# First layer: the attention probabilities' high and low halves, formed for one score bank at a time

### What does this kernel compute?

```python
scores = jnp.einsum('bhid,bhjd->bhij', q, k) / np.sqrt(HD)
scores = jnp.where(causal[None, None], scores, -jnp.inf)
attn = jax.nn.softmax(scores, axis=-1)
out = jnp.einsum('bhij,bhjd->bhid', attn, v)
```

### Which lines change?

The high part is formed in three operations, each over one bank's columns and each waiting only for that bank's exponential, and the low part likewise. The semaphores `p_hi` and `p_lo` now count three for each head. Nothing else is altered.

```diff
+BANKCOLS = ((0, T), (T, 2 * T), (2 * T, PTW))
...
         def probs_hi(eng, h):
-            eng.wait_ge(exp_done, 3 * h + 3)
             if h >= 2:
                 eng.wait_ge(av_mm, h - 1)
-            if h < P_HI_ON_ACT:
-                ins = eng.activation(pT[:, h % 2, 0, :], ex[:, h % 2, :], ACT.Copy)
-            else:
-                ins = eng.tensor_copy(pT[:, h % 2, 0, :], ex[:, h % 2, :])
-            ins.then_inc(p_hi, 1)
+            for b, (c0, c1) in enumerate(BANKCOLS):
+                eng.wait_ge(exp_done, 3 * h + b + 1)
+                if h < P_HI_ON_ACT:
+                    ins = eng.activation(pT[:, h % 2, 0, c0:c1], ex[:, h % 2, c0:c1], ACT.Copy)
+                else:
+                    ins = eng.tensor_copy(pT[:, h % 2, 0, c0:c1], ex[:, h % 2, c0:c1])
+                ins.then_inc(p_hi, 1)
...
                     if 0 <= h < H0:
-                        pool.wait_ge(p_hi, h + 1)
-                        pool.wait_ge(exp_done, 3 * h + 3)
-                        pool.tensor_tensor(pT[:, h % 2, 1, :], ex[:, h % 2, :], pT[:, h % 2, 0, :],
-                                           ALU.subtract).then_inc(p_lo, 1)
+                        for b, (c0, c1) in enumerate(BANKCOLS):
+                            pool.wait_ge(p_hi, 3 * h + b + 1)
+                            pool.wait_ge(exp_done, 3 * h + b + 1)
+                            pool.tensor_tensor(pT[:, h % 2, 1, c0:c1], ex[:, h % 2, c0:c1], pT[:, h % 2, 0, c0:c1],
+                                               ALU.subtract).then_inc(p_lo, 1)
...
-                    pe.wait_ge(p_lo, h + 1)
+                    pe.wait_ge(p_lo, 3 * h + 3)
...
-                            act.wait_ge(p_lo, h - 1)
-                        for b, (c0, c1) in enumerate(((0, T), (T, 2 * T), (2 * T, PTW))):
+                            act.wait_ge(p_lo, 3 * (h - 1))
+                        for b, (c0, c1) in enumerate(BANKCOLS):
```

### Where does the old version spend its time?

The page is one execution under the profiler, slowest core; times in us unless marked ns, Lnnn a source line. Parts: engine busy times, 40 slices in busy tenths (PEclk is TensorE's granted clock), DMA queues, the critical chain, the costliest instruction groups (busy, mean ns, idle before and its releaser), DMA issues. The chain is left out here.

```text
span 375.3 us, 7353 instructions; the slowest of 8 cores (368.8 to 375.3 us)
## 1 busy us (share of the span) xinstructions
PE 316.1 (84%) x2767; PEld 210.6 (56%) x2767; DVE 298.4 (80%) x641; ACT 210.6 (56%) x368; POOL 192.2 (51%) x116
## 2 busy tenths in 40 slices
PE   5935469898699979999788998898999869997994
PEld 1421125455254445555357876676878767775883
DVE  5597956999999856788888789899988944869654
ACT  3653375595666766644476675555876715443221
POOL 6346448477558555722447456254577543756000
PEclk9975559999899999999999999899999989998999
DMA  8757750000002111300413321113243440550000
GB/s 200 201 148 235 174 219 2 2 3 0 2 1 70 44 59 58 114 2 0 110 42 112 100 72 57 59 58 104 83 167 86 111 139 13 176 169 16 0 2 28
DMA packets 15919, 30.36 MB, mean 81 GB/s; under 512 B 2137, under 2 KB 11227, under 8 KB 15884
## 3 DMA queue, kind: packets, MB, share of 16 engines
q1 hardware_dynamic: 15884, 29.89, 26.8%
HBM read 28.02 MB, written 1.84 MB: 80 GB/s over the span
## 5 line engine op out<-in xcount | busy, mean ns | idle before, releaser
L86 PE MATMUL bank<-s_xT,b_wffn 128*128 128x512 f16 x192 | 49.8, 401 | 4.8 <-DVE b_g L990 4.8
L1253 POOL TENSOR_TENSOR a_pn<-a_ex,a_pn 128x768 f16<-128x768 f32 x16 | 26.4, 1649 | 49.8 <-DVE a_pn L1536 49.8
L539 POOL TENSOR_TENSOR b_pT<-b_ex,b_pT 128x1280 f16<-128x1280 f32 x16 | 43.0, 2687 | 16.2 <-ACT b_pT L389 16.2
L1135 POOL TENSOR_TENSOR s_w<-s_stage_pieces,s_w 128x1600 f16<-128x1600 f32 (+2 forms) x13 | 39.6, 3045 | 17.3 <-ACT s_w L1126 16.8
L802 ACT ACTIVATE b_ex<-bank 128x512 f32<-128x512 f32 (+1 forms) x48 | 21.8, 526 | 29.1 <-PE bank L599 26.9
L86 PE MATMUL bank<-s_xo,s_w 128*128 128x256 f16 x300 | 36.7, 279 | 0.0
L377 POOL TENSOR_TENSOR b_hT<-b_gp,b_hT 128x512 f16<-128x512 f32 x15 | 21.6, 1441 | 28.7 <-ACT b_hT L808 28.7
L86 PEld LDWEIGHTS bank<-s_xo,s_w 128*128 128x128 f16 x300 | 30.0, 101 | 4.6 <-issue 0.4
L86 PEld LDWEIGHTS bank<-s_xT,b_wffn 128*128 128x128 f16 x192 | 17.6, 102 | 25.1 <-DVE b_g L990 5.7
L891 DVE CUSTOM_DVE_ANT_0 b_masked<-bank,b_causal 128x512 bf16<-128x512 f32 (+1 forms) x64 | 27.2, 484 | 3.4 <-PE bank L569 3.4
L569 PE MATMUL bank<-b_ks,b_qs 48*128 48x512 f16 (+1 forms) x64 | 16.8, 376 | 12.9 <-DMA b_ks<-qk_stacks 8.5
(11 more groups left out here) (229 smaller groups left out, 785.9 us busy)
## 6 DMA issues: line engine op xcount, KB each, us to landing
s_stage_pieces<-in_w SPq DMA_DIRECT2D x8, 800.0 KB, 4.4
fp_codes<-in_codes SPq DMA_DIRECT2D x6, 512.0 KB, 8.5
fp_scales<-in_scales SPq DMA_DIRECT2D x6, 512.0 KB, 10.7
s_stage_pieces<-in_w SPq DMA_DIRECT2D x4, 768.0 KB, 5.3
b_stage<-in_wqk SPq DMA_DIRECT2D x4, 512.0 KB, 4.3
s_stage_pieces<-in_wo SPq DMA_DIRECT2D x4, 512.0 KB, 3.7
s_stage_pieces<-in_wqk SPq DMA_DIRECT2D x4, 512.0 KB, 3.9
qk_stacks<-b_raw SPq DMA_DIRECT2D x12, 128.0 KB
```

The source lines that it names most:

```text
L86: mm = pe.matmul(out, lhs[c][a], rhs[c][b], start=start and c == 0 and i == 0, stop=stop and c == n - 1 and i == 2, skip_group_check=True)
L539: pool.tensor_tensor(pT[:, h % 2, 1, :], ex[:, h % 2, :], pT[:, h % 2, 0, :], ALU.subtract).then_inc(p_lo, 1)
L1135: eng.tensor_tensor(lo, full, hi, ALU.subtract).then_inc(self.lo_done, 1)
L1253: pool.tensor_tensor(pn[:, n % 2, 1, :], ex[:, n % 2, :], pn[:, n % 2, 0, :], ALU.subtract).then_inc(pn_lo, 1)
```

### How fast was the old version?

| | |
|---|---|
| median time | 376.99 us |
| profiled execution, its own time | 377.01 us |
| span of its slowest core | 375.3 us (cores 368.8 to 375.3) |
| TensorE busy | 316.1 us, 84% |
| VectorE busy | 298.4 us, 80% |
| ScalarE busy | 210.6 us, 56% |
| GpSimd busy | 192.2 us, 51% |
| granted TensorE clock by core | 0.930 to 0.940 |
| low part of the probabilities, GpSimd | 16 operations, 43.0 us, 2687 ns mean |
| high part on ScalarE / on VectorE | 12 operations, median 1290 ns / 4 operations, median 824 ns |

### Faster or slower?

Slower: a run takes 0.95% more time than it did.

The changed kernel takes 380.05 us (median), the kernel before 376.63 us in the same comparison; the ratio is 1.0095, 95% interval 1.0058 to 1.0132, or 2.2 to 5.0 us. One run before and two after lie above 400 us and count as disturbed; the ratio leaves such runs out.

A forecast was written before the change was run, and what follows sets the result against it. VectorE was taken as the tight engine of the first layer's head loop, busy 19.53 of 20.00 us. Of 1.0 to 1.4 us saved there, perhaps a third reaches the end: 376.6 us, between 375.3 and 378.0.

The forecast's parts named there:

- the exchange between VectorE and GpSimd in heads 12 to 15: Heads 12 to 15: pieces let GpSimd's hidden low part, stretched from 1.21 to 1.61 us, in sooner; VectorE's later pieces wait.
- the strongest way to the other side: Heads 12 to 15: in two or three steps cast pieces wait 1.2 us each, delaying the gate's chain; 378.0 us, slower 0.25.
- The likeliest case: Whole kernel: within 0.2% of the time before, chance 0.42; the expected time was 376.6 us.
- The rival: Heads 12 to 15: remaining VectorE pieces wait 1.2 us each for GpSimd in two or three steps; 378.0 us, slower 0.25.
- GpSimd's low part: First layer's loop: three pieces take about 3.2 us, 0.6 us more, but start some 0.7 us sooner, ending about when before.
- The gain on VectorE in heads 0 to 11: First layer's loop: shorter waits behind GpSimd's subtraction save 1.0 to 1.4 us on VectorE, perhaps a third reaching the end.
- two others: Two other VectorE waits in the first layer's loop, each expected to shorten by 0.1 to 0.3 us.
- The operation named, on 16 columns: Tiny VectorE operation, 1.49 us where it met GpSimd's 1280-column subtraction, 0.23 us elsewhere; 0.9 us gain counted there.
- ScalarE's three copies: High part, heads 0 to 11: three copies cost about 0.1 us more per head, mostly ahead of a tanh with slack.

### Why the prediction of 376.6 us, likeliest unchanged, was wrong

**The main cause.** The change costs time because VectorE's cast of heads 12 to 15, once one operation of 0.82 us, became three between which GpSimd's instructions get in. A piece that meets one lasts until that GpSimd instruction has ended: the three together took 1.05, 1.91, 2.89 and 1.91 us in the four heads. From head 12's first exponential to head 15's cast the time rose from 19.55 to 22.4 us, nearly all of it between the casts of heads 14 and 15. With that cast alone put back to one operation the kernel took 377.03 us beside 377.70 us before, ratio 1.000 (0.997 to 1.003), against 1.0095 (1.0058 to 1.0132) for the change, 380.05 beside 376.63 us. With all pieces kept and GpSimd's hidden low part held back until the third was done, it took 376.92 us, ratio 0.998 (0.9943 to 1.0017).

**The step that failed: how the exchange between VectorE and GpSimd in heads 12 to 15 was weighed.** The prediction saw it, as the strongest way to the other side: pieces that "wait 1.2 us each for GpSimd" in two or three steps, at 378.0 us. It happened in three of the four heads, in head 14 twice: in heads 13 and 14 with the hidden low part, in heads 14 and 15 with the first piece of the probabilities' low part. The likeliest case treated it as about balanced, since pieces let the hidden low part in sooner. In the trace the exchange is unequal: GpSimd's hidden low part gained 0.4 us in head 14 (1.22 instead of 1.61 us) and nothing in head 13 (1.43 us both times), VectorE lost about 1.0 us at each of four meetings, and the extra cast time over the four heads is 7.76 - 3.30 = 4.5 us. Slack took up part of that, all of head 13's; head 14's 2.1 us reached the end of the step. Weighed at its measured lengths it belonged in the sum and not beside it.

**The rival was too small as well.** Three terms lacked. First, GpSimd takes up the first low piece as soon as the high part's first piece is there, so a cast piece can wait for that too, as in heads 14 and 15. Second, the shifted steps made another pair meet: in head 15's step VectorE's product that unpacks a weight chunk began together with GpSimd's hidden low part and took 2.21 us instead of 1.21. With GpSimd's low part whole and only VectorE's cast in pieces it took 1.22 us, and the step from head 14's cast to head 15's was 6.7 us instead of the 8.6 us of the change, half of that difference by this product and half by head 14's cast, which met one GpSimd instruction less. Third, after head 15's casts TensorE stood idle for 3.06 us, its clock was at half for 3.4 us on all eight cores, and its next six matmuls took 1.92 us instead of 1.46. From the last of these casts to the last of the gate's first products the median rose from 5.7 to 7.1 us. In the two kernels without loss TensorE never stood so long there (1.07 us) and its clock did not fall.

**The gain on VectorE in heads 0 to 11 was right in kind and roughly in size.** Forecast: shorter waits behind the subtraction, 1.0 to 1.4 us on VectorE, a third of it at the end. The terms as given (0.9 us, and 0.1 to 0.3 us at each of two others) add up to 1.1 to 1.5 us. The stretch up to head 12's cast became 1.2 us shorter, but 0.7 us of this is only the cast's earlier start; up to head 12's exponentials it is 0.5 us. The operation named, on 16 columns, went from 1.49 to 0.69 us, but the next one rose from 0.17 to 0.59, since it now met the next piece: 0.4 us were saved there and not 0.9. How much of the 0.5 us is due to this and how much to where the clock happened to fall was not separated; with the cast in one piece and the same pieces on the other engines it was 0.5 us too.

**ScalarE's three copies** were called nearly free, 0.1 us more per head, and they were, at 0.2 us: three took 1.47 us together, one 1.29. With all of them in, and all of GpSimd's, the kernel was even with the one before.

**GpSimd's low part** was forecast 0.6 us longer per head, off the path. It was 0.3 us longer back to back (2.91 instead of 2.62 us), and in the changed kernel off the path, where TensorE waited for the gate instead. In the last head it was on the path as soon as the cast was whole: there the three pieces took 3.88 us, because VectorE's weight product got in and the last piece took 1.66 us instead of 0.67, and TensorE waited 1.07 us. The kernel with only this part in pieces took 380.39 us beside 377.70, ratio 1.0079 (1.0030 to 1.0127). The last step is 1.2 us of that; another 1.9 us lies ahead of head 12's cast, some 1.1 us of it by TensorE's clock, at half near 120 us on seven of eight cores.

That VectorE and GpSimd exclude each other is what the Trainium skill says in "SBUF — State Buffer", section "Who interferes with whom": the two share a pair of SBUF ports, and whoever issues first holds it for the whole instruction while the other fully blocks. It says this of a VectorE instruction in a mode that uses both of its port pairs, which a copy or cast can enter, and of one with two inputs in SBUF beside a GpSimd instruction that reads SBUF. The trace agrees: the second piece, 0.42 us alone, ended 0.29 us after GpSimd's instruction of 1.22 us, and the third, 0.28 us alone, 0.15 us after the next one. That the cast runs in such a mode no run here shows. The same section says ScalarE waits for no one: its copies showed none of these waits (398 to 685 ns for a piece on all cores).

What stays open: why the clock falls near 120 us in both kernels with whole copies on ScalarE and one other part in pieces, and in none of the other four; what made up the other 0.8 us ahead of head 12's cast in the kernel with only GpSimd's low part in pieces; and why the profiled executions spend between 196.1 and 198.4 us (medians) behind the first layer, which no kernel here changes.

### What carries over to other kernels?

Where VectorE and GpSimd block each other on SBUF data, as here, cutting an operation of one in pieces gives the other a place to enter between them. A VectorE piece of 0.4 or 0.3 us then took 1.4 or 1.2 us, and a GpSimd piece of 0.67 us took 1.66 us. So before cutting, look at what the other engine has pending at each cut; if the cut is wanted, let the other engine's next instruction wait for the last piece, which took the loss away here. Whether pieces on GpSimd and ScalarE alone gain anything is not shown: with them the time was that of the kernel before. A way to the other side that the trace shows happening already, here as a GpSimd operation stretched by 0.2 and 0.4 us in two of four heads, belongs in the sum.

### What had not been expected of the hardware

- The exchange is unequal, because the one that came second paid at most for what was left of the other's instruction, and VectorE's casts are the shorter ones. The same two operations met before and after: in head 14 GpSimd came 0.22 us after a cast of 0.82 us had begun and lost 0.4 us, with 0.6 us of the cast left; a cast piece that came 0.12 us after GpSimd's 1.22 us had begun lost 1.0 us, with 1.1 us left. With the piece behind it VectorE lost 2.1 us in that head.
- It works in both directions: a cut GpSimd operation let VectorE's weight product in and lost 1.0 us, in each of the three other kernels with GpSimd's low part in pieces.
- TensorE's clock fell near 120 us in two kernels, on all eight cores of one and on seven of the other, and in none of the other four traces, in a part of the loop where one of the two had no changed operation. In that kernel two steps took 2.5 us longer than before on the median core. Totals of kernels that differ by 1% can hold such a fall, and stretches from trace to trace separate it.
